# A two-stage Perceiver kernel: key parts written straight out of PSUM, more buffers, other step orders, layer norms by chunk

**Profiler page.** The page is one execution under the profiler, slowest core; times in us unless marked ns, Lnnn a source line. Parts: engine busy times, 40 slices in busy tenths (PEclk is TensorE's granted clock), DMA queues, the critical chain, the costliest instruction groups (busy, mean ns, idle before and its releaser), DMA issues. The chain is left out here.

```text
span 2306.3 us, 62461 instructions
## 1 busy us (share of the span) xinstructions
PE 1995.1 (87%) x26880; PEld 1185.7 (51%) x26880; DVE 1483.3 (64%) x2497; ACT 1249.5 (54%) x1781; POOL 472.7 (20%) x439
## 2 busy tenths in 40 slices
PE   8899999999889586999779999999999997757888
PEld 4466666667644253333345555555555554334333
DVE  4566666666534586455478788787888883466444
ACT  3466666666542261322257777777777776335222
POOL 4232233233120330111121221211212110041000
PEclk8799999999999568999879999999999997857999
DMA  3444544545300300111445455455454540030110
GB/s 131 99 109 121 130 113 128 124 111 130 74 2 1 55 3 15 30 34 41 84 75 96 79 86 97 73 88 94 75 92 88 86 82 2 10 48 2 34 27 31
DMA packets 63919, 161.43 MB, mean 70 GB/s; under 512 B 21796, under 2 KB 26020, under 8 KB 63268
## 3 DMA queue, kind: packets, MB, share of 16 engines
q1 hardware_dynamic: 63652, 157.53, 32.3%
HBM read 68.13 MB, written 1.05 MB: 30 GB/s over the span
## 5 line engine op out<-in xcount | busy, mean ns | idle before, releaser
L555 ACT ACTIVATE Pb<-ps 128x1024 f32<-128x1024 f32 (+2 forms) x640 | 627.2, 1002 | 220.2 <-PE ps L504 154.0
L611 DVE TENSOR_REDUCE MX<-ps 128x2 f32<-128x804 f32 (+1 forms) x383 | 364.5, 983 | 92.6 <-PE ps L471 87.7
L524 PE MATMUL ps<-Pb,V 128*17 128x64 f32 (+1 forms) x13312 | 368.4, 250 | 2.6 <-issue 1.8
L655 POOL TENSOR_TENSOR HL<-C,HL 128x402 bf16<-128x402 f32 x248 | 248.6, 1012 | 569.3 <-DVE HL L598 569.3
L613 DVE TENSOR_REDUCE MX<-ps 128x1 f32<-128x402 f32 (+1 forms) x512 | 265.7, 568 | 71.7 <-PE ps L475 67.2
L524 PEld LDWEIGHTS ps<-Pb,V 128*17 128x17 f32 (+1 forms) x13312 | 253.7, 98 | 78.1 <-issue 40.0
L598 DVE TENSOR_TENSOR HL<-C 128x402 bf16<-128x402 f32 x248 | 197.5, 813 | 132.6 <-DMA KST<-HL 105.8
L447 PE MATMUL ps<-CT,W 128*128 128x402 f32 (+1 forms) x512 | 219.1, 554 | 24.6 <-DMA CT<-ctxT 24.3
L471 PE MATMUL ps<-KST,QW 50*128 50x402 bf16 (+1 forms) x1024 | 178.6, 344 | 53.2 <-DVE MX L611 25.7
L455 PE MATMUL ps<-W,CT 128*128 128x128 f32 (+1 forms) x1664 | 223.3, 282 | 0.1
L455 PEld LDWEIGHTS ps<-W,CT 128*128 128x128 f32 (+1 forms) x1664 | 198.4, 189 | 26.0 <-DVE MX L613 11.2
(11 more groups left out here) (234 smaller groups left out, 2496.8 us busy)
## 6 DMA issues: line engine op xcount, KB each, us to landing
KST<-HL SPq DMA_DIRECT2D x640, 100.1 KB, 3.0
CT<-ctxT SPq DMA_DIRECT2D x64, 800.5 KB, 5.1
KST<-HL SPq DMA_DIRECT2D x256, 50.0 KB, 2.7
CT<-experts SPq DMA_DIRECT2D x32, 192.0 KB, 2.3
QS<-ABO SPq DMA_DIRECT2D x36, 128.0 KB, 3.3
CT<-trees SPq DMA_DIRECT2D x16, 256.5 KB, 2.7
W<-wpack SPq DMA_DIRECT2D x1, 2776.5 KB, 13.6
KST<-HL SPq DMA_DIRECT2D x16, 128.0 KB, 3.4
```

Source lines behind the costliest of these rows:

```text
L524: mm = nc.tensor.matmul(ps[32 * quad:32 * quad + m, SUM, oc:oc + nh * S], V[0:n, b % 2, tile, v0:v0 + m], Pb[0:n, buffer(b, x), ti * att.W ...
L555: nc.scalar.activation(Pb[0:n, buffer(b, x), 0:banks * 512].rearrange("p (a c) -> p a c", a=banks), score_banks(b, x)[0:n, 0:banks, :], AC ...
L611: nc.vector.reduce_max(MX[:, b % 2, 2 * j:2 * j + 2], work(job)[:, :, 0:n], AX.X).then_inc(freed["dve"], 1)
L655: nc.gpsimd.tensor_tensor(HL[:, 1, c0:c0 + n], full_keys(b)[:, c0:c0 + n], HL[:, 0, c0:c0 + n], ALU.subtract).then_inc(klo, 1)
```

**Starting point.**

| | before |
|---|---|
| median of three runs | 2307.35 us |
| profiled execution, its own time | 2308.1 us |
| profiled execution, span of the core | 2306.3 us |
| TensorE matmul busy | 1995.1 us (87%) |
| VectorE busy | 1483.3 us (64%) |
| ScalarE busy | 1249.5 us (54%) |
| GpSimd busy | 472.7 us (20%) |
| mean granted TensorE clock | 0.922 |

**Task.**

```python
# x: (32, 64, 128), ctx: (32, 1601, 128)
x = x + L0_xattn(layernorm(x), ctx)   # diagonal attention, cross attention with 8 heads, dense feed forward
x = x + L0_attn(layernorm(x))         # self attention with rotary positions
x = x + L0_ffn(layernorm(x))          # 32 routed experts
x = x + L1_xattn(layernorm(x), ctx)   # cross attention, 16 heads
x = x + L1_attn(layernorm(x))         # self attention over chosen rows
x = x + L1_ffn(layernorm(x))          # eight trees

# inside a cross attention, for each item:
Q = q_in @ Wq + bq;  K = ctx @ Wk + bk;  V = ctx @ Wv + bv
out = softmax(Q @ K.T / sqrt(d)) @ V

def layernorm(x): return (x - mean(x)) / sqrt(var(x) + 1e-5)
```

**Patch.** The bf16 high part of the keys is written out of PSUM by ScalarE, and the low part by VectorE, which reads PSUM and the high part; the float32 copy and GpSimd's step are gone. A bank that held keys is free once both have read it. The parts alternate between HL and C, so that there are two buffers; a third context buffer lies in an activation tile that is not in use. Both order strings are new. In the layer norm each chunk has its own variance, root and reciprocal, ScalarE squares out of PSUM ahead of VectorE's copy, and the spread is four matmuls with a broadcast column as the stationary operand and the identity as the moving one, without the diagonal on VectorE.

```diff
 ORDERS = {
-    16: ("K0 M0 S0 H0 K1 K2 K3 H1 H2 S1 M1 P-1 H3 V0 M2 S2 V1 M3 S3 M4 P0 M5 S4 P1 M6 M7 S5 P2 P3 M8 S6 V2 V3 M9 S7 "
-         "M10 P4 M11 S8 P5 M12 M13 S9 P6 P7 M14 S10 M15 P8 P9 S11 P10 R0 S12 P11 "),
-    8: ("K0 K1 K2 H0 M0 V0 H1 P-1 S0 M1 M2 K3 V1 H2 V2 V3 H3 M3 S1 S2 M4 M5 M6 P0 P1 M7 M8 P2 M9 S3 M10 "
-        "M11 S4 M12 M13 S5 M14 M15 S6 P3 P4 P5 R0 ")}
+    16: ("M0 K0 K1 H0 H1 P-1 S0 M1 K2 K3 S1 H2 H3 V0 M2 S2 V1 M3 S3 M4 P0 M5 S4 P1 M6 S5 M7 P2 M8 S6 M9 P3 P4 S7 "
+         "M10 P5 M11 S8 M12 P6 P7 M13 S9 V2 M14 S10 M15 P8 P9 S11 V3 P10 R0 P11 S12 "),
+    8: ("P-1 M0 M1 K0 K1 K2 H0 K3 V0 H1 H2 H3 M2 S0 M3 V1 M4 S1 M5 S2 M6 M7 M8 P0 P1 M9 S3 M10 M11 S4 M12 V2 M13 "
+         "S5 M14 S6 V3 M15 P2 P3 P4 R0 P5 ")}
-        return {"K": ["act"], "V": ["act"], "M": ["dve"], "R": ["act", "dve"] if self.halved else ["act"]}[job[1]]
+        return {"K": ["act", "dve"], "V": ["act"], "M": ["dve"], "R": ["act", "dve"] if self.halved else ["act"]}[job[1]]
...
         def spread(role, eng, call, c, ready):
-            diag_s, spread_s = sem("diag"), sem("spread")
-            n = NC * call + c
-            if role == "dve":
+            spread_s = sem("spread")
+            if role == "pe":
                 eng.wait_ge(*ready)
-                nc.vector.tensor_tensor(ck(C, c).rearrange("p (t q) -> p t q", t=4),
-                                        w("ident").unsqueeze(1).broadcast_to([128, 4, 128]),
-                                        COL[:, 4 * c:4 * c + 4].unsqueeze(2).broadcast_to([128, 4, 128]), ALU.mult
-                                        ).then_inc(diag_s, 1)
-            if role == "pe":
-                eng.wait_ge(diag_s, n + 1)
-                nc.tensor.matmul(hi_bank(c), w("ones"), ck(C, c), start=True, stop=True).then_inc(spread_s, 1)
+                for i in range(4):
+                    mm = nc.tensor.matmul(hi_bank(c)[:, i * 128:(i + 1) * 128],
+                                          COL[:, 4 * c + i:4 * c + i + 1].broadcast_to([128, 128]), w("ident"),
+                                          start=True, stop=True)
+                mm.then_inc(spread_s, 1)
...
+        def layernorm(role, eng, call, src, dst, ready, gain=None, shift=None, banks_ready=None):
...
+            def pe_variance(c):
+                eng.wait_ge(sq_s, n + c + 1)
+                for i in range(4):
+                    t = 4 * c + i
+                    mm = nc.tensor.matmul(hi_bank(c)[:, i:i + 1], C[:, t * 128:(t + 1) * 128], w("mean", 0, 1),
+                                          start=True, stop=True)
+                mm.then_inc(var_s, 1)
+            def pe_spread(c):
+                spread(role, eng, rows, c, (rc_s, n + c + 1))
+            def act_square(c):
+                eng.wait_ge(mean_s, n + c + 1)
+                nc.scalar.activation(ck(C, c), lo_bank(c), ACT.Square).then_inc(sq_s, 1)
+            def act_deviation(c):
+                eng.wait_ge(var_s, n + c + 1)
+                nc.scalar.activation(DEV[:, 4 * c:4 * c + 4], hi_bank(c)[:, 0:4], ACT.Sqrt, bias=epst[:, 0:1]).then_inc(sd_s, 1)
...
+            def dve_centred(c):
+                eng.wait_ge(sq_s, n + c + 1)
+                nc.vector.tensor_copy(ck(dst, c), lo_bank(c)).then_inc(xc_s, 1)
...
+                pe_centre(0)
+                pe_centre(1)
+                if banks_ready is not None:
+                    eng.wait_ge(*banks_ready)
+                pe_variance(0)
+                pe_centre(2)
+                pe_variance(1)
+                pe_centre(3)
+                pe_variance(2)
+                pe_spread(0)
+                pe_variance(3)
+                for c in range(1, NC):
+                    pe_spread(c)
...
+                act_square(0)
+                act_square(1)
+                act_deviation(0)
+                act_square(2)
+                act_deviation(1)
+                act_square(3)
+                act_deviation(2)
+                act_deviation(3)
...
+                dve_centred(0)
+                dve_centred(1)
+                dve_reciprocal(0)
+                dve_centred(2)
+                dve_reciprocal(1)
+                dve_centred(3)
+                dve_reciprocal(2)
+                dve_scale(0)
+                dve_reciprocal(3)
+                for c in range(1, NC):
+                    dve_scale(c)
...
+            spare = T if past else A
...
-            def full_keys(b):
-                return C[:, 0:NK] if b else ABO[:, 3 * N:3 * N + NK]
+            def keys(b):
+                return C[:, :].bitcast(BF16).rearrange("p (a n) -> p a n", a=2) if b % 2 else HL
+            def context(b):
+                return CT[:, b % 3, :] if b % 3 < 2 else spare[:, 0:NK]
+            def context_in(b):
+                return s_ctx[b % 3], 16 * (len(range(b % 3, B, 3)) * past + b // 3 + 1)
...
-                if b >= 2:
-                    eng.wait_ge(klo, 4 * items + 4 * (b - 1) + j + 1)
+                if j == 0 and b >= 2:
+                    eng.wait_ge(*kst_landed(b - 2))
                 eng.wait_ge(*filled_with(job))
-                nc.scalar.activation(full_keys(b)[:, c0:c0 + n], work(job)[:, 0:n], ACT.Identity, bias=bias(f"bk{t[-1]}")
+                nc.scalar.activation(keys(b)[:, 0, c0:c0 + n], work(job)[:, 0:n], ACT.Identity, bias=bias(f"bk{t[-1]}")
...
-            def dve_keys_high(b, j):
+            def dve_keys_low(b, j):
                 job = (b, "K", j)
                 c0, n = att.kchunks[j]
-                if j == 0 and b:
-                    eng.wait_ge(*kst_landed(b - 1))
                 eng.wait_ge(*emptied(job, "act"))
-                full = full_keys(b)[:, c0:c0 + n]
-                nc.vector.tensor_tensor(HL[:, 0, c0:c0 + n], full, full, ALU.max).then_inc(khi, 1)
+                nc.vector.scalar_tensor_tensor(keys(b)[:, 1, c0:c0 + n], work(job)[:, 0:n], bias(f"bk{t[-1]}"),
+                                               keys(b)[:, 0, c0:c0 + n], ALU.add, ALU.subtract).then_inc(freed["dve"], 1)
...
-            def pool_keys_low(b, j):
-                c0, n = att.kchunks[j]
-                eng.wait_ge(khi, 4 * items + 4 * b + j + 1)
-                nc.gpsimd.tensor_tensor(HL[:, 1, c0:c0 + n], full_keys(b)[:, c0:c0 + n], HL[:, 0, c0:c0 + n], ALU.subtract
-                                        ).then_inc(klo, 1)
             def sp_context(b):
-                eng.wait_ge(*filled_with((b - 2, "V", len(att.vjobs) - 1)))
-                eng.dma_start(CT[:, b % 2, :], ctxT[b]).then_inc(s_ctx[b % 2], 16)
+                if b == 2:
+                    eng.wait_ge(sem("proj_sum"), NC * (past + 1))
+                else:
+                    eng.wait_ge(*filled_with((b - 3, "V", len(att.vjobs) - 1)))
+                eng.dma_start(context(b), ctxT[b]).then_inc(s_ctx[b % 3], 16)
             def sp_stack(b):
-                eng.wait_ge(klo, 4 * items + 4 * (b + 1))
+                eng.wait_ge(*emptied((b, "K", 3), "dve"))
...
+                sp_context(3)
                 for b in range(B):
                     for kind, j in att.order:
                         if kind == "H" and j == 3 and b + 2 < B:
                             sp_stack(b + 2)
-                        if kind == "V" and j == 3 and b + 3 < B:
-                            sp_context(b + 3)
+                        if kind == "V" and j == 3 and b + 4 < B:
+                            sp_context(b + 4)
...
+            keys_out = cross_attention(role, eng, XA0, "first", "bo0")
             if role == "pe":
                 eng.wait_ge(stream, 16)
-            s = layernorm(role, eng, 0, X, T, None)
+            s = layernorm(role, eng, 0, X, T, None, banks_ready=keys_out)
...
```

More of the change, by code:

```diff
@@ L282, in layernorm @@
             rows = call + (call > 0)
-            if role == "pe":
[L284 to L299, removed]
+            first = NC * rows + 1
+            def pe_centre(c):
+                if ready is not None:
+                    eng.wait_ge(ready[0], ready[1] + c)
+                nc.tensor.matmul(lo_bank(c), w("centre"), ck(src, c), start=True, stop=True).then_inc(mean_s, 1)
+            def pe_variance(c):
[5 more added lines that the diff above has]
+                mm.then_inc(var_s, 1)
@@ new lines, in pe_spread, with act_shift @@
+            def pe_spread(c):
[6 more added lines that the diff above has]
+                nc.scalar.activation(DEV[:, 4 * c:4 * c + 4], hi_bank(c)[:, 0:4], ACT.Sqrt, bias=epst[:, 0:1]).then_inc(sd_s, 1)
+            def act_shift(c):
+                eng.wait_ge(scaled_s, n - NC + c + 1)
+                nc.scalar.activation(ck(dst, c), ck(dst, c), ACT.Identity, bias=bias(shift)).then_inc(out_s, 1)
@@ new lines, in dve_centred, with dve_reciprocal, dve_scale @@
+            def dve_centred(c):
+                eng.wait_ge(sq_s, n + c + 1)
+                nc.vector.tensor_copy(ck(dst, c), lo_bank(c)).then_inc(xc_s, 1)
+            def dve_reciprocal(c):
+                eng.wait_ge(sd_s, n + c + 1)
```

(75 more changed lines are left out.)

1 line of the change is left out of this document (removed).

**Estimate beforehand.** TensorE was taken to bound both cross attentions; 40 us of its waits there and 18 us from nine layer norms summed to 58 us, to about 2249 us. Predicted were 2250 us, between 2215 and 2290 us.

**Effect.** Change in run time: -3.6%.

The changed kernel takes 2220.74 us (median of four runs, 2216.74 to 2226.96) where the kernel before, with the runs taken beside it, takes 2308.26 us. The ratio is 0.9639, with a 95% interval of 0.9603 to 0.9674. The profiled execution has a span of 2215.0 us, 91.3 us less than the 2306.3 us of before.

The account below looks back on a forecast made before the run.

Parts of the forecast that it names:

- the right side: Whole kernel: faster by over 0.5%, chance 0.86; within 0.5%, 0.06; slower by over 0.5%, 0.08.
- The layer norms: Nine layer norms: variance, root and spread of a chunk start ahead of the last centring, 2 us saved in each, 18 us.
- only TensorE's idle time could be won: Both cross attentions: no matmul is taken out, so only TensorE's idle time, some 108 us, can be won back.
- The three waits: TensorE's waits in the cross attentions: first maxima 34.4 us, keys 24.3 us, second maxima 25.7 us; 84.4 us together.
- the half of them: Cross attentions: half of the 84.4 us of waits comes back, 40 us, since TensorE soon meets the next limit.
- The cause that was named first: Cross attentions: the single HL buffer makes VectorE stand 105.8 us until its DMAs land; two buffers start the stack microseconds earlier.
- VectorE's key step and its load: Cross attentions: VectorE's key step falls from its mean of 813 ns, easing the 25.7 us wait of the second's maxima.
- The next limit: Second cross attention: freed TensorE soon meets VectorE, busy 81%, and ScalarE, busy 75% of the window.
- The way to the other side: Cross attentions: held key banks block next jobs, 0.6 us more for each of 256 key chunks, a fifth exposed; about 2338 us.

**Why the prediction came out on the right side, and short by a third.**

Forecast were 2250 us, between 2215 and 2290 us; measured were 2220.74 us. The gain is 87.5 us where 58 us had been summed.

**The main cause.** The two cross attentions gave 72.9 of the 91.3 us between the profiled spans, in two ways. In the first one the gain of 43.1 us came with the new step orders (26.8 us) and with the third context buffer that they need, together with an earlier low part (18.2 us). With the changed key path and two parts buffers, but two contexts and the old orders (but for a few low-part and maxima steps that had to move), it still took 545.0 us (543.1 before). With the third context and the last low part placed ahead of the values it took 526.8 us, and with the new orders too 500.0 us. None of these does it alone: the new orders by themselves in the kernel before made it 674.2 us and the whole 10.6% slower, and the changed kernel with two contexts took 610.9 us there and 2477.54 us in all. These two differ in the key path, its two buffers and the layer norms, so under the new orders the path and its buffers do shorten the first attention; whether the 500.0 us need them was not tested, as no run has the new orders and three contexts on the old path. In the second attention the key path out of PSUM does most: with it and neither the extra buffers nor the new orders, 774.5 us fell to 751.2 us, and the orders gave the 6 us down to 744.7 us. The layer norms gave the rest, 18.4 us outside the attentions; put back in the changed kernel, they cost 22.9 us, a part of it through a lower granted clock.

**The step that failed: that only TensorE's idle time could be won.** The prediction reckoned that the cross attentions do the same matmuls, so at most their idle time could shrink, and expected 40 us of it back. The idle time did shrink by 43.9 us. But 29.0 us more came off the busy time, from 502.1 to 485.4 us and from 706.2 to 693.9 us. The sum had no term for it. The orders do most of this: with the old ones in the changed kernel TensorE is busy 507.3 and 704.9 us. Another part is the clock, which the prediction left as it was. Its mean in the two attentions went from 0.991 and 0.978 to 0.997 and 0.989; TensorE was busy 41.8 us at the lower of its two levels (1.2 and 2.4 GHz) before and 16.8 us after. At that level a key matmul took 876 ns at the median in place of 501, a score matmul 314 in place of 219, so the 25.0 us fewer are worth some 8 to 11 us, an estimate from these durations. Most of that lies in the second attention (31.6 us at the lower level before, 13.4 us after), and the key path with the old orders has nearly all of it (15.2 us). The rest goes with the orders: in the first attention TensorE changes 1053 times from one kind of matmul to another with the new ones, 749 times with the old ones, and at such a change matmuls run into one another. A part can be seen in the shift rows. The timeline of TensorE before has them stand alone, and the keys start 0.32 us behind them:

```profile
338.24 0.38 PE L487 MATMUL ps<-WB,MH 128*2 128x128 bf16 x4
338.56 2.30 PE L447 MATMUL ps<-CT,W 128*128 128x402 f32 x6
```

After, they run in the midst of the products of the values (first row and last row 0.16 us apart):

```profile
301.85 0.22 PE L525 MATMUL ps<-WB,MH 128*2 128x128 bf16 x1
301.85 0.13 PEld L562 LDWEIGHTS ps<-Pb,V 128*17 128x17 f32 x6
301.85 0.24 PE L562 MATMUL ps<-Pb,V 128*17 128x64 f32 x3
...
302.01 0.22 PE L525 MATMUL ps<-WB,MH 128*2 128x128 bf16 x1
```

That is up to 0.3 us in an item, some 10 us in 32. The largest other piece in the first attention are the scores: the time in which they run and no matmul started earlier still does is 106.8 us with the old orders in the changed kernel and 94.5 us with the new ones. The profile models the ends of matmuls, so this says where the time went, not why.

**The three waits and the half of them: near in number, in part by luck.** The prediction added up 34.4 us of the first attention's maxima, taken for the landing of the next stack, 24.3 us of the keys for a context and 25.7 us of the second's maxima for VectorE, and expected half back. The reading of the first was right: these maxima start 0.06 us after VectorE's first high part of an item (at 341.51 and 341.45 us of the kernel before), and both follow the landing. After the change they wait 4.7 us. Of the second, 6.8 us lie ahead of the first attention and 5.0 us between the two, and these stay; only the 12.5 us in the second attention went, and they went as well where the new key path had two contexts. Of the third, 5.7 us lie between the attentions and stay. So 66.9 us could be won there and 62.2 us were, and new waits took a part back. That the idle time came to 43.9 us, close to the 40 us, is luck in so far as the orders, which gave the first attention most, had no term in the sum, and the buffer that was named first gave nothing that shows.

**The cause that was named first, the single buffer of the bf16 key parts, is right for the kernel before and wrong as the source of the gain.** The prediction held that VectorE stands until its DMAs have landed, and that two buffers end this. VectorE's 105.8 us of waiting for landed stacks were real, and with the old orders a second buffer is worth a lot once the float32 copy is gone: 606.1 against 545.0 us in the first attention. With the new orders and three contexts no gain from it shows: with one buffer the changed kernel took 2210.82 us. The orders put the maxima, which need the landed stack in any case, ahead of the keys; a key step that waits for the same landing then waits for nothing new. The Trainium skill, "Trainium Kernel Development and Optimization", section Best Practices, advises to double-buffer for performance, to overlap transfers with compute. These runs agree for the context (2477.54 us with two buffers, 2220.74 with three), disagree for the parts in the new orders (2210.82 us with one, 2220.74 with two), and the measurement decides.

**VectorE's key step and its load: right.** The step was to get shorter and so to ease the second attention's maxima. It fell from a mean of 813 ns to 635 ns. The old one took 0.57 us alone and 1.32 us beside GpSimd's, as the timeline of the kernel before shows in the second attention:

```profile
1418.45 0.57 DVE L598 TENSOR_TENSOR HL<-C 128x402 bf16<-128x402 f32 x1
...
1420.56 2.12 POOL L655 TENSOR_TENSOR HL<-C,HL 128x402 bf16<-128x402 f32 x2 [0.51 <-DVE HL L598]
...
1421.80 1.32 DVE L598 TENSOR_TENSOR HL<-C 128x395 bf16<-128x395 f32 x1
```

The last of these started while GpSimd was at work and ended 0.44 us after it. The Trainium skill, "SBUF — State Buffer", section Summary: rules for kernel authors, has it that a VectorE instruction with two SBUF inputs and a GpSimd instruction that reads SBUF don't overlap: the one issued second waits for the other. The trace agrees. The new step reads PSUM and one SBUF tensor beside no GpSimd step of the keys, and ranges over 623 to 639 ns. In the second attention VectorE's time for it fell from 101.6 to 74.9 us, and TensorE's waits for VectorE before the maxima from 31.0 us to none among those listed. With the new key path but the old orders and two contexts 13.2 us of them were left, so the last part is the orders'.

**The next limit: right in kind.** The freed TensorE was to meet the next limit, for which the prediction named the load of VectorE and ScalarE. In the second attention new waits for ScalarE came up, 29.2 us of the scores for the exponentials (9.0 us before) and 17.3 us of the maxima for ScalarE's values (1.7 us before).

**The layer norms: right mechanism, small error.** Variance, root and spread were to start ahead of the last centring, worth 2 us in each of nine, 18 us. Variance and root do; the first spread starts at 1896.45 us, behind the last centring at 1894.70 us. The eighth gave 3.0 us to its first scaling, and the stretches outside the cross attentions gave 18.4 us together.

**The way to the other side, key banks held longer, did not come.** It had been feared that a key bank, held until VectorE has followed ScalarE, blocks the next jobs. After the change none of the listed waits of TensorE in the two attentions ends with VectorE, and the low part starts 0.6 us after the high part of its chunk. It came where ScalarE had to wait for a landed stack: with one parts buffer, two contexts and the old orders TensorE waited 48.5 us before the first attention's maxima for VectorE's low parts.

**What to carry to other kernels.**

Draw the loop, not the share: which transfer must land before the step that gives the next transfer, and what else stands between them in the same DMA queue. A load that is queued behind twelve issues of 0.6 to 0.8 us each is late by all of them, though its own issue takes 0.3 to 0.6 us, and in these runs a buffer paid where it took such a load out of the loop. Step order and number of buffers have to be tried together: the orders that won 33 us in the two attentions with three contexts cost 10.6% by themselves. And a matmul engine's busy time in a profile is no floor: with nothing but the order changed it fell by 4.3% in one attention and 1.6% in the other. Read the granted clock beside it before a difference is put down to the order, as a kernel that waits more may also run at a lower clock, as the two slowest here did (0.87 and 0.88 over the whole, against 0.93).

**What the runs showed of the hardware.**

Small matmuls ran inside one another: four of 128 by 2 and the products of 128 by 17 started within 0.2 us in the changed kernel, while four of the first alone held TensorE for 0.32 us. VectorE's copy of a key chunk took 0.57 us alone (402 columns) and 1.32 us (395 columns) when it was issued while GpSimd worked on the same tiles. In the kernel before, the median key matmul took 501 ns in the stretches at the higher clock level and 876 ns at the lower, the median maxima matmul 335 and 517 ns, and the median score matmul of the first attention 219 and 314 ns.
